# One visit to the silu table for graphs 2 and 3, and graph 2's down product behind the scores of a later unit

## The edit

On ScalarE the call of `silu(2)` moves down past five calls into the visit that serves `silu(3)`, and its own pair of table calls goes. On TensorE the call of `down(2)` moves down past `turn_weights(0, 1, 0)`, `attend(0, 0, 1)`, `head_features(1, 1)` and both scores of unit 4 (graph 1, first unit), so that it stands ahead of the first scores of unit 5. The lists of VectorE, GpSimd and SyncE stay as they are.

```diff
@@ ScalarE @@
             rms(3)
             relu_ht3(1)
             et_evac(0, 0, 0)
-            table_silu()
-            silu(2)
-            table_log_exp()
             cols_evac(1)
             et_evac(0, 0, 1)
             exp(0, 2, 0)
             exp(0, 2, 1)
             table_silu()
+            silu(2)
             silu(3)
             table_log_exp()
             rstd(2, 3)
@@ TensorE @@
             hidden(3, 1)
             columns(1)
             head_features(1, 0)
-            down(2)
             turn_weights(0, 1, 0)
             attend(0, 0, 1)
             head_features(1, 1)
             scores(1, 0, 0)
             scores(1, 0, 1)
+            down(2)
             scores(1, 1, 0)
             down(3)
             turn_weights(0, 1, 1)
```

## The program it belongs to

```python
h = relu(layernorm(x)); x = x + L0(h, adj)   # gated graph convolution, elu
h = relu(layernorm(x)); x = x + L1(h, adj)   # normalised Laplacian, softplus
h = relu(layernorm(x)); x = x + L2(h, adj)
h = relu(layernorm(x)); x = x + L3(h, adj)

def L2(x, adjacency):
    agg = epsilon * x + adjacency @ x
    h = agg @ W1 + b1                         # 128 -> 512
    h = silu(rmsnorm(h) * rms_weight)
    return h @ W2 + b2                        # the "down product", 512 -> 128

def L3(feats, adj):                           # 8 heads
    f = feats @ fc_w + fc_b                   # per head
    logits = (f @ q_w + q_b) + (f @ k_w + k_b).T
    logits = leaky_relu(logits + (1 - adj) * NEG, 0.01)
    return sigmoid((softmax(logits) @ f) @ fp_w + fp_b + feats)
```

## Where the time went without the edit

| | before |
|---|---|
| time, median of 2 runs | 164.59 us (163.89 to 165.28) |
| time of the profiled execution | 164.87 us |
| its span on the slowest core | 162.7 us (cores from 158.5 to 162.7) |
| PE (TensorE matmul) busy | 141.8 us, 87% |
| ACT (ScalarE) busy | 119.7 us, 74% |
| DVE (VectorE) busy | 117.0 us, 72% |
| POOL (GpSimd) busy | 76.1 us, 47% |

### Profiler output for the unedited kernel

The page is one execution under the profiler, slowest core; times in us unless marked ns, Lnnn a source line. Parts: engine busy times, 40 slices in busy tenths (PEclk is TensorE's granted clock), DMA queues, the critical chain, the costliest instruction groups (busy, mean ns, idle before and its releaser), DMA issues.

```text
span 162.7 us, 3125 instructions; the slowest of 8 cores (158.5 to 162.7 us)
## 1 busy us (share of the span) xinstructions
PE 141.8 (87%) x932; PEld 115.2 (71%) x932; DVE 117.0 (72%) x512; ACT 119.7 (74%) x344; POOL 76.1 (47%) x133
## 2 busy tenths in 40 slices
PE   6866949999685967798979979999999999999990
PEld 6844634967564847695757959779777888888990
DVE  3374982952999685976999988784865789688832
ACT  3346856834755589788999899789898898989811
POOL 8714550003555081693039009994744683785000
PEclk9999995557999699999999999999999999999998
DMA  3785960000000000000000000000000000000021
GB/s 91 177 209 52 246 185 2 0 0 0 0 0 2 2 0 4 0 1 2 4 2 2 2 5 0 0 3 4 1 4 0 4 2 0 0 4 0 26 71 32
DMA packets 9229, 4.63 MB, mean 28 GB/s; under 512 B 3229, under 2 KB 8830, under 8 KB 9214
## 3 DMA queue, kind: packets, MB, share of 16 engines
q1 hardware_dynamic: 9214, 4.45, 11.4%
HBM read 3.88 MB, written 0.52 MB: 27 GB/s over the span
## 4 chain that ended last, share of the span: by engine, by line
PE 59%; DVE 15%; SPq 9%; DMA 5%; issue 4%; ACT 3%; POOL 3%; POOLq 0%; DVEq 0%
PE ps_x L1370 18%; PE ps_o L1620 15%; SPq L264 9%; PE ps_s L1370 8%; PE ps_t L1604 6%; DMA fpb_rows<-L_gnn_fp_b_dram 5%; POOL S L425 3%; PE ps_t L1370 3%; PE ps_x L1604 3%; DVE S L1131 2%; DVE xn L952 2%; DVE S L1144 1%; DVE st L941 1%; PE ps_x L1542 1%; PE ps_x L1374 1%
## 5 line engine op out<-in xcount | busy, mean ns | idle before, releaser
L425 POOL TENSOR_SCALAR S<-S,rc 128x256 f32<-128x256 f32 x56 | 31.9, 585 | 23.1 <-DVE rc L1150 23.1
L1620 PE MATMUL ps_o<-G,ET 128*128 128x128 f32 x256 | 34.3, 278 | 0.0
L1620 PEld LDWEIGHTS ps_o<-G,ET 128*128 128x128 f32 x256 | 31.1, 192 | 1.8 <-issue 1.5
L614 ACT ACTIVATE S<-S,nm 128x256 f32<-128x256 f32 x64 | 31.9, 502 | 0.1
L1131 DVE CUSTOM_DVE_ANT_0 S<-ps_s,A 128x256 f32<-128x256 f32 x64 | 23.9, 420 | 7.0 <-issue 7.0
L1144 DVE SCALAR_TENSOR_TENSOR S<-S 128x1024 f32<-128x1024 f32 x16 | 19.8, 1235 | 0.0
L625 ACT ACTIVATE ET<-ps_t 128x512 f32<-128x512 f32 x20 | 11.9, 595 | 4.2 <-PE ps_o L1620 3.0
L1604 PE MATMUL ps_t<-ident,S 128*128 128x128 f32 x80 | 12.5, 279 | 0.4 <-POOL S L425 0.4
L1370 PE MATMUL ps_s<-key_rows,qk_cols 32*128 32x256 bf16 x64 | 11.3, 273 | 1.5 <-DVE mx L1131 1.5
L614 ACT ACTIVATION_READ_ACCUMULATOR S<-S,nm 128x1 f32 x64 | 12.4, 193 | 0.0
L1604 PEld LDWEIGHTS ps_t<-ident,S 128*128 128x128 f32 x80 | 9.0, 141 | 1.9 <-issue 1.1
(11 more groups left out here) (261 smaller groups left out, 369.2 us busy)
## 6 DMA issues: line engine op xcount, KB each, us to landing
A<-adj_dram SPq DMA_DIRECT2D x4, 256.0 KB, 4.4
x_in<-x_dram SPq DMA_DIRECT2D x4, 128.0 KB, 3.4
w_sb<-L_gnn_W_dram SPq DMA_DIRECT2D x2, 256.0 KB, 5.8
G<-L_gnn_fc_w_dram SPq DMA_DIRECT2D x1, 512.0 KB, 5.8
G<-L_gnn_fp_w_dram SPq DMA_DIRECT2D x1, 512.0 KB, 6.3
out_dram<-x_in SPq DMA_DIRECT2D x4, 128.0 KB, 1.9
rmsw_rows<-L_gnn_rms_weight_dram SPq DMA_DIRECT2D x1, 256.0 KB, 5.5
key_rows<-qk_cols SPq DMA_DIRECT2D x12, 4.0 KB
```

Source lines behind the costliest of these rows:

```text
L425: last = pool.tensor_scalar(weights, weights, rc[n % RING][:, k:k + 1], 1.0, ALU.mult, ALU.mult)
L614: ins = act.activation(scores_, scores_, ACT.Exp, bias=nm[n % RING][:, k:k + 1], scale=-1.0, accum_out=sm[n % RING][:, k:k + 1])
L1620: last = pe.matmul(ps_o[:, i * D:(i + 1) * D], ET[j][:, m, i * P:(i + 1) * P], G[p][:, m, h, :], start=(h == 0 and i == 0 and m == 0), sto ...
```

## Measured

Change in run time: +2.8%.

The changed kernel is slower. Its median is 169.52 us (11 runs, 168.01 to 178.21) beside 165.19 us of the kernel before (10 runs, 163.89 to 167.89); the ratio is 1.028, with a 95% interval of 1.020 to 1.036. In some executions the cores of one die run longer at a lower granted clock; medians and ranges take in all runs, the ratios and their intervals only those without this.

A forecast was written before the change was run, and what follows sets the result against it. The prediction took TensorE's nearly gapless queue as the bound: the saved loads give nothing and the queue runs about 2.45 us later, so from 164.59 us it forecast 166.9 us, with a range of 165.4 to 168.0.

The forecast's parts named there:

- the saved loads: ScalarE: two table loads of 1.28 us each go; these 2.56 us lie off the path, so ScalarE gains only idle time.
- the scores of unit 5 would begin 2.45 us later: TensorE: scores start at 99.55 us, before at 97.10, behind VectorE's residual and minimum; the queue is about 2.45 us later.
- TensorE's full queue from 106 us on: TensorE, 106 to 150 us: busy 43.62 of 44.00 us at full clock, with almost no idle time to absorb lateness.
- only the gaps put into TensorE's queue count: TensorE, where the change acts: its nearly gapless queue sets the end; two other waits replace one, about 2.45 us later.
- the kernel before takes 164.59 us: Whole kernel: the unchanged kernel's time of 164.59 us, the starting point of the forecast.
- the time might come out near 163 us: If ScalarE, busy 39.71 of 44 us, paces that stretch: 164.59 - 2.56 + 1.15 = 163.2 us; no separate chance given.

## Review

### Why the prediction was wrong

The prediction was 166.9 us with a range of 165.4 to 168.0, and a chance of 0.16 for slower by over 2%; the kernel took 169.52, a ratio of 1.028 to the kernel before.

The main cause of the measured outcome is the order on VectorE: the residual of graph 2 stands there ahead of the row minimum of unit 4. With the down product moved behind that unit's scores and its silu made later, the residual holds the minimum back, and TensorE stood 2.04 us at the scores of unit 5 (`scores(1, 1, 0)`); behind that wait its granted clock was half of full, 1.2 in place of 2.4 GHz. The stage from graph 3's squares sum on TensorE to the last group of products grew from 72.2 to 76.4 us, and with only the two row minimums put ahead of the residual it was 73.4 us, without that wait and without the fall.

Point by point:

- That the saved loads are worth nothing, as TensorE's own queue releases the work behind them: right. ScalarE waited 4.14 us for TensorE there in place of 0.39. With the silu joined and the down product left in its old place the stage was 3.9 to 6.5 us longer than before; nothing came back from the loads. The Trainium skill, page "ScalarE: Activation LUTs", section "What ACT_TABLE_LOAD costs", states about 1283 ns for a load, and the trace agrees with 1.28 us. The same section of the Trainium skill adds about 1380 ns of drain for each switch; here the measurement decides, as in the changed kernel the load begins 0.01 us behind the exponentials and the silu 0.02 us behind the load.
- That the scores of unit 5 would begin 2.45 us later, by way of silu 2 (end at 95.50 us), the down product, the residual with its moments (1.23 us) and the minimum (0.87 us): right in mechanism and nearly in size. Measured were 2.6 us. A third wait, 0.30 us for the copy of the turned weights, was not foreseen; the down product waited for silu 2 behind it all the same.
- That TensorE's full queue from 106 us on would absorb nothing of it: right. It was busy 44.00 of 44.00 us there, and with the clock kept full by filling products the stage still ended 2.6 us later than before.
- That only the gaps put into TensorE's queue count, so that it is later by these 2.45 us and no more: this is the step that failed. The sum took the full clock of the kernel before over into the kernel after, though it had itself put two new waits into TensorE's queue. In the changed kernel the granted clock fell to 0.50 of full behind the wait on all eight cores (0.57 on the mean over 100 to 104 us on the slowest), and graph 3's down product took 3.1 to 3.7 us in place of 2.05. With 8 products of the identity that kept TensorE working through most of the wait (0.25 us of it were left) and add nothing to the output, the scores began just as late, but the clock stayed full and the stage was 74.8 us. The missing term is thus 76.4 - 74.8 = 1.6 us, and 2.6 + 1.6 = 4.2 us is the growth of the stage, beside a difference of 4.33 us between the medians (169.52 - 165.19).
- That the kernel before takes 164.59 us, the median of two runs: ten runs gave 165.19. So 0.60 of the 2.62 us between forecast and result is the starting point and 1.6 us the clock; the rest, 0.4 us, is the lateness of the scores (2.6 us, where the forecast put 2.31 on its starting point) and what the medians and the stage differ by.
- That the time might come out near 163 us, because ScalarE and not TensorE paces the later stretch: it didn't. The loads are gone, and the time rose all the same; from 106 to 150 us on the slowest core TensorE was busy 44.00 of 44.00 us and ScalarE 38.72.

The Trainium skill, page "TensorE: Matmul & The Clock Gate", section "What's actually happening", says of the engine that "the default state is throttled, and activity releases the throttle". The trace agrees: in the changed kernel the clock fell behind the idle stretch, and with work put into that stretch it didn't.

### What to carry to other kernels

When a call moves to a later place in one engine's list, look at what stands behind its consumer in the other engines' lists: here the consumer of the moved product stood ahead of the very minimum that TensorE waited for, and putting that minimum first on VectorE gave back 3.0 of 4.2 us. The new waits on TensorE cost twice here: 2.6 us by the lateness of the scores, and 1.6 us by the half clock behind them. When you cost a new wait, ask for both. The two saved loads were worth nothing, as ScalarE then stood 4.14 us waiting for TensorE in place of 0.39.

### What the runs showed of the hardware

A wait of 1.04 us, as in the kernel before, left TensorE's granted clock at 2.4 GHz on all eight cores; so did waits of 0.29 and 0.75 us with the minimums put ahead of the residual. The changed kernel, with waits of 0.30, 0.74 and 2.04 us on TensorE between 92 and 100 us, had a fall to 1.2 GHz on all eight. With the down product moved alone, where the 0.74 us were missing, the same 2.04 us brought a fall on six cores (a stage of 75.6 us) and none on two (74.0 us); and with the silu joined alone, in or behind a wait of 3.71 us, it was again six of eight. So the same wait cost 1.6 us more in the stage on one core than on its neighbour. What spared the two cores, these runs don't show. Nor does a fall always set the time: in that profile of the down product moved alone the slowest core, 167.2 us, was one that kept its clock, as it began the stage last, at 86.49 us. With eight products of the identity put into the wait of the changed kernel, the clock stayed full on all eight cores. An f32 product of 128 columns stands as two records in the trace, and 16 of them took 3.67 us at full clock.
